# Two all-expert layers without engine loops, and a gather ring of twelve places

## The diff under test

The two all-expert layers lose their loops on TensorE, ScalarE, VectorE and in the queue that loads the gates; every wait then has a constant in place of an expression of the loop's counter. Waits, buffers and order within a chunk stay. The gathered tiles have twelve places instead of eight. Two semaphores of the attention layer are now shared with earlier ones, which keeps the number of semaphores.

```diff
-GATHER_RING, SCATTER_RING, COMBINE_RING = 8, 4, 4
+GATHER_RING, SCATTER_RING, COMBINE_RING = 12, 4, 4
...
-            with sp.Fori(1, NCH // 2) as c:
-                for u in range(2):
-                    sp.wait_ge(gate_scaled, c * (2 * E) + (m.q0 + CREDIT - (1 - u) * E))
-                    gates_load(sp, m, u, bass.ds(c * (2 * CH) + u * CH, CH))
+            for i in range(2, NCH):
+                sp.wait_ge(gate_scaled, m.q0 + CREDIT + (i - 1) * E)
+                gates_load(sp, m, i % 2, slice(i * CH, (i + 1) * CH))
...
         def experts_pe(pe, m):
...
-            with pe.Fori(0, NCH // 2) as c:
-                for q in range(2 * E):
-                    hidden(c, q // E, q % E, 0)
-                    if q:
-                        result(c, q - 1)
-                    for n in range(1, M):
-                        hidden(c, q // E, q % E, n)
-                result(c, 2 * E - 1)
+            for q in range(NCH * E):
+                hidden(q)
+                if q:
+                    result(q - 1)
+            result(NCH * E - 1)
 
         def experts_act(act, m):
-            M = m.M
-            with act.Fori(0, NCH // 2) as c:
-                for q in range(2 * E):
...
+            for q in range(NCH * E):
+                act.wait_ge(hidden_ready, m.g0 + q + 1)
+                act.wait_ge(gate_scaled, m.q0 + q + 1)
+                nc.scalar.activation(hid[:, q % 2, 0], ps[q % BANKS][:], ACT.Gelu, bias=m.b1[:, q % E, 0:1]).then_inc(hid_ready, 1)
...
         def experts_dve(dve, m):
-            M = m.M
-            with dve.Fori(0, NCH // 2) as c:
-                for q in range(2 * E):
...
+            for q in range(NCH * E):
+                scale_dve(dve, m, q)
+                if q:
+                    add_dve(dve, m, q - 1)
+            add_dve(dve, m, NCH * E - 1)
...
         def dense_pe(pe, m):
             norm_done(pe, m.s)
-            with pe.Fori(0, NCH // 2) as c:
-                for q in range(2 * E + 2):
...
+            for q in range(NCH * E + 2):
+                if q < NCH * E:
+                    pe.wait_ge(hid_ready, m.g0 + q + 1 + BANKS - CREDIT)
+                    nc.tensor.matmul(ps[q % 2][:], m.w[0][:, q % E, :], chunk(flat, q // E), start=True, stop=True).then_inc(hidden_ready, 1)
...
         def dense_act(act, m):
             act.wait_ge(m.bn_ready, 1)
-            with act.Fori(0, NCH // 2) as c:
-                for q in range(2 * E + 1):
...
+            for q in range(NCH * E + 1):
...
         def dense_dve(dve, m):
-            with dve.Fori(0, NCH // 2) as c:
-                for q in range(2 * E):
...
+            for q in range(NCH * E):
+                scale_dve(dve, m, q)
+                if q:
+                    add_dve(dve, m, q - 1)
+            add_dve(dve, m, NCH * E - 1)
...
-            q4.feat, q4.v_done, q4.ones = sem("attn_feat"), sem("attn_v_done"), sem("attn_ones")
-            q4.kv_ready, q4.kv_sb, q4.out_ready = sem("attn_kv_ready"), sem("attn_kv_sb"), sem("attn_out")
+            q4.feat, q4.v_done = sem("attn_feat"), sem("attn_v_done")
+            q4.kv_sb, q4.out_ready = sem("attn_kv_sb"), sem("attn_out")
...
+        q4.ones, q4.kv_ready = Signal(d.padded, 1), Signal(d.zeroed, 1)
```

More of the change, by code:

```diff
@@ L604, in experts_pe @@
             norm_done(pe, m.s)
[L606 to L619, removed]
@@ L621, in experts_pe @@
-            with pe.Fori(0, NCH // 2) as c:
-                for q in range(2 * E):
-                    hidden(c, q // E, q % E, 0)
-                    if q:
-                        result(c, q - 1)
-                    for n in range(1, M):
-                        hidden(c, q // E, q % E, n)
-                result(c, 2 * E - 1)
-        def experts_act(act, m):
-            M = m.M
-            with act.Fori(0, NCH // 2) as c:
-                for q in range(2 * E):
[L634 to L639, removed]
@@ L641, in scale_dve, with hidden, result @@
-        def scale_dve(dve, m, c, q):
+            def hidden(q):
+                pe.wait_ge(hid_ready, m.g0 + q + 1)
+                nc.tensor.matmul(ps[q % BANKS][:], m.w1[:, q % E, :], chunk(flat, q // E), start=True, stop=True).then_inc(hidden_ready, 1)
+            def result(q):
+                pe.wait_ge(gate_scaled, m.q0 + q + 1)
+                pe.wait_ge(hid_ready, m.g0 + q + 1 + BANKS)
+                nc.tensor.matmul(ps[6 + q % 2][:], m.w2[:, q % E, 0, :], hid[:, q % 2, 0, :], start=True, stop=True).then_inc(y_ready, 1)
@@ new lines, in experts_pe, with scale_dve @@
+            for q in range(NCH * E):
[3 more added lines that the diff above has]
+            result(NCH * E - 1)
+        def experts_act(act, m):
+            for q in range(NCH * E):
+                act.wait_ge(hidden_ready, m.g0 + q + 1)
+                act.wait_ge(gate_scaled, m.q0 + q + 1)
+                nc.scalar.activation(hid[:, q % 2, 0], ps[q % BANKS][:], ACT.Gelu, bias=m.b1[:, q % E, 0:1]).then_inc(hid_ready, 1)
+        def scale_dve(dve, m, q):
+            i, e = q // E, q % E
@@ L643, in scale_dve @@
             for n, (half, lo, hi) in enumerate(GATE_PARTS):
-                if (half, lo) == (q // E, q % E):
-                    if m.kind == "dense":
+                if (half, lo) == (i % 2, e):
+                    if m.kind != "dense":
+                        dve.wait_ge(gates_in[n], m.gates_in0 + 16 * (i // 2 + 1))
+                    elif i < 2:
                         dve.wait_ge(gates_in[n], m.gates_in0 + 16)
-                    else:
-                        dve.wait_ge(gates_in[n], c * 16 + (m.gates_in0 + 16))
@@ L649, in scale_dve @@
-            dve.wait_ge(y_ready, c * (2 * E) + (m.q0 + q + 1))
-            dve.wait_ge(added[m.s], c * (2 * E) + (q + 1))
-            u, e = q // E, q % E
-            b2 = m.bo if m.kind == "dense" else m.b2
[L653 to L656, removed]
@@ L657, in scale_dve, with add_dve @@
-            ins.then_inc(gate_scaled, 1)
-        def add_dve(dve, m, c, q):
-            dve.wait_ge(gate_scaled, c * (2 * E) + (m.q0 + q + 1 + CREDIT))
+            dve.wait_ge(y_ready, m.q0 + q + 1)
+            dve.wait_ge(added[m.s], q + 1)
+            b2 = m.bo if m.kind == "dense" else m.b2
+            nc.vector.scalar_tensor_tensor(scaled[:, q % 2], ps[6 + q % 2][:], b2[:, e:e + 1], gate_bc[:, i % 2, e, :], ALU.add, ALU.mult).then_inc(gate_scaled, 1)
+        def add_dve(dve, m, q):
+            dve.wait_ge(gate_scaled, m.q0 + q + 1 + CREDIT)
@@ L662, in add_dve @@
             if q % E:
-                dve.wait_ge(added[m.s], c * (2 * E) + (q + CREDIT))
-            xi = xT[:, bass.ds(c * (2 * CH) + (q // E) * CH, CH)]
+                dve.wait_ge(added[m.s], q + CREDIT)
+            xi = chunk(xT, q // E)
             nc.vector.tensor_tensor(xi, xi, scaled[:, q % 2], ALU.add).then_inc(added[m.s], 1)
         def experts_dve(dve, m):
-            M = m.M
-            with dve.Fori(0, NCH // 2) as c:
-                for q in range(2 * E):
[L671 to L677, removed]
+            for q in range(NCH * E):
+                scale_dve(dve, m, q)
+                if q:
+                    add_dve(dve, m, q - 1)
@@ new lines, in dense_pe @@
+            for q in range(NCH * E + 2):
+                if q < NCH * E:
+                    pe.wait_ge(hid_ready, m.g0 + q + 1 + BANKS - CREDIT)
+                    nc.tensor.matmul(ps[q % 2][:], m.w[0][:, q % E, :], chunk(flat, q // E), start=True, stop=True).then_inc(hidden_ready, 1)
+                if 1 <= q <= NCH * E:
+                    r = q - 1
+                    pe.wait_ge(hid_ready, m.g0 + r + 1 + BANKS)
+                    pe.wait_ge(m.act2, r + 1)
+                    nc.tensor.matmul(ps[2 + r % 2][:], m.w[1][:, r % E, :], hid[:, r % 2, 0, :], start=True, stop=True).then_inc(m.hidden2, 1)
+                if q >= 2:
+                    r = q - 2
+                    pe.wait_ge(m.act2, r + 1 + CREDIT)
+                    pe.wait_ge(gate_scaled, m.q0 + r + 1)
+                    nc.tensor.matmul(ps[6 + r % 2][:], m.w[2][:, r % E, :], hid[:, r % 2, 1, :], start=True, stop=True).then_inc(y_ready, 1)
@@ L1153, in dense_dve @@
-        def dense_dve(dve, m):
-            with dve.Fori(0, NCH // 2) as c:
-                for q in range(2 * E):
[L1156 to L1159, removed]
+            for q in range(NCH * E + 1):
+                if q < NCH * E:
+                    e = q % E
+                    act.wait_ge(hidden_ready, m.g0 + q + 1)
+                    act.wait_ge(m.act2, q + 1)
+                    nc.scalar.activation(hid[:, q % 2, 0], ps[q % 2][:], ACT.Relu, bias=m.bn_bias[:, 0, e:e + 1], scale=m.bn_scale[:, 0, e:e + 1]).then_inc(hid_ready, 1)
+                if q:
+                    r, e = q - 1, (q - 1) % E
+                    act.wait_ge(m.hidden2, r + 1)
+                    act.wait_ge(gate_scaled, m.q0 + r + 1)
```

(17 more changed lines are left out.)

## The computation

```python
# second pair: top 2 of 8 by softmax, all others get a gate of zero
for e in range(E):
    h = gelu(tokens @ w1[e] + b1[e])          # 128 -> 128
    y = h @ w2[e] + b2[e]                     # 128 -> 128
    out = out + combine[:, e:e + 1] * y
# third pair: a softmax over all experts, from the mean over the batch
h = relu(bn(einsum('bfd,edh->bfeh', x, W1) + b1))
h = relu(bn(einsum('bfeh,ehk->bfek', h, W2) + b2))
y = einsum('bfeh,ehd->bfed', h, Wo) + bo
return einsum('bfed,fe->bfd', y, w)
# first and fourth pair: top 2 of 8; hidden 341 (gated silu) and 512 (gelu)
```

## The kernel as it stood

| | before |
|---|---|
| median of three runs | 1501.07 us (1496.75 to 1501.87) |
| profiled execution: time / span | 1504.58 / 1502.8 us |
| TensorE busy | 1178.3 us (78%) |
| VectorE / ScalarE / GpSimd busy | 817.1 / 724.0 / 595.8 us |
| GpSimd gathers of the sparse layers (L967) | x142, 137.8 us |
| GpSimd scatters of the sparse layers (L972) | x142, 143.5 us |
| matmuls of the all-expert layers (L612, L618; L1127, L1132, L1137) | 67.5, 67.9; 66.6, 65.9, 65.8 us |
| instruction queues (q8, q14) | 45 and 46 packets |

### Profiler output for the unedited kernel

The page is one execution under the profiler, slowest core; times in us unless marked ns, Lnnn a source line. Parts: engine busy times, 40 slices in busy tenths (PEclk is TensorE's granted clock), DMA queues, the critical chain, the costliest instruction groups (busy, mean ns, idle before and its releaser), DMA issues.

```text
span 1502.8 us, 19722 instructions
## 1 busy us (share of the span) xinstructions
PE 1178.3 (78%) x5315; PEld 725.0 (48%) x5315; DVE 817.1 (54%) x1961; ACT 724.0 (48%) x1548; POOL 595.8 (40%) x605
## 2 busy tenths in 40 slices
PE   7475767664676999967599978699997786899994
PEld 2354545544455766643334445344442345566663
DVE  2897687777766333336567735355454337433333
ACT  5444433433355444437334466555657355454543
POOL 4777777777303777750000001000000000577773
PEclk9687778766587999989799999799998896799996
DMA  7778778769310111146575500210001101111115
GB/s 209 228 229 272 233 251 270 224 204 308 116 56 24 50 52 49 50 115 181 141 173 144 87 1 1 70 43 0 0 0 70 57 1 56 36 49 51 52 51 173
DMA packets 118058, 164.48 MB, mean 109 GB/s; under 512 B 23764, under 2 KB 81256, under 8 KB 117485
## 3 DMA queue, kind: packets, MB, share of 16 engines
q0 software_dynamic: 32128, 93.24, 20.1%
q1 hardware_dynamic: 85551, 69.60, 17.0%
q10 hardware_dynamic: 288, 0.52, 0.1%
HBM read 143.68 MB, written 20.54 MB: 109 GB/s over the span
## 4 chain that ended last, share of the span: by engine, by line
PE 42%; POOL 20%; DVE 13%; issue 11%; DMA 7%; ACT 6%; SPq 0%; DVEq 0%; ACTq 0%; POOLq 0%
POOL arena L2360 12%; POOL arena L967 4%; PE bank L1127 4%; PE bank L843 4%; PE bank L1137 4%; DMA arena<-x_rows,sparse_index 3%; PE bank L1132 3%; PE bank L860 3%; PE bank L618 3%; POOL y_rows L972 3%; PE bank L612 3%; DVE spare L2091 3%; PE bank L226 3%; PE bank L237 2%; PE bank L851 2%
## 5 line engine op out<-in xcount | busy, mean ns | idle before, releaser
L2360 POOL DMA_INDIRECT arena<-quad_table,index x256 | 251.6, 983 | 88.0 <-issue 74.3
L2091 DVE SCALAR_TENSOR_TENSOR spare<-arena,corner,spare 128x128 f32<-128x128 f32 x768 | 225.8, 348 | 75.6 <-ACT spare L1645 68.6
L967 POOL DMA_INDIRECT arena<-x_rows,sparse_index x142 | 137.8, 971 | 225.4 <-DVE sparse_index L823 182.7
L843 PE MATMUL bank<-wbig,arena 128*128 x426 | 170.2, 509 | 0.0
L972 POOL DMA_INDIRECT y_rows<-scaled,sparse_index x142 | 143.5, 1011 | 58.1 <-issue 39.3
L1541 PE MATMUL bank<-hid,deform_w 128*128 128x128 f32 x558 | 114.7, 391 | 43.4 <-ACT hid L1655 43.4
L1645 ACT ACTIVATE spare<-arena,corner 128x128 f32<-128x128 f32 x256 | 85.1, 394 | 106.4 <-DMA arena<-quad_table,index 82.4
L860 PE MATMUL bank<-wbig,hid 128*128 (+1 forms) x994 | 134.5, 275 | 0.0
L1541 PEld LDWEIGHTS bank<-hid,deform_w 128*128 128x128 f32 x558 | 107.1, 296 | 53.6 <-ACT hid L1655 53.6
L1535 PE MATMUL bank<-ident,spare 128*128 128x128 f32 x279 | 57.0, 336 | 94.0 <-DVE spare L2091 93.8
L860 PEld LDWEIGHTS bank<-wbig,hid 128*128 128x128 f32 (+1 forms) x994 | 122.1, 192 | 0.4 <-issue 0.2
(11 more groups left out here) (329 smaller groups left out, 2230.6 us busy)
## 6 DMA issues: line engine op xcount, KB each, us to landing
arena<-gates_dram SPq DMA_DIRECT2D x5, 2048.0 KB, 14.4
arena<-gates_dram SPq DMA_DIRECT2D x5, 1280.0 KB, 13.1
wbig<-_L_conv_embedding_inputs SPq DMA_DIRECT2D x16, 392.0 KB, 6.7
quad_table<-rowmaj SPq DMA_DIRECT2D x16, 256.0 KB, 4.9
arena<-quad_table,index POOLq DMA_INDIRECT x256, 3.8
x_rows<-rowmaj SPq DMA_DIRECT2D x16, 256.0 KB, 2.3
xpad<-y_rows SPq DMA_DIRECT2D x16, 256.0 KB, 3.3
flat<-y_rows SPq DMA_DIRECT2D x16, 256.0 KB, 3.8
```

The source lines that it names most:

```text
L843: mm = nc.tensor.matmul(ps[1 + 2 * part + j % 2][:, 0:wide], t_.x[:, j % 2], wbig[:, at], start=True, stop=True)
L967: nc.gpsimd.indirect_dma_start(out=t_.xin[:, j % GATHER_RING], out_offset=None, in_=m.x_rows, in_offset=row).then_inc(t_.gathered[j % GATH ...
L2091: ins = nc.vector.scalar_tensor_tensor(dst, src, w, dst, ALU.mult, ALU.add)
L2360: nc.gpsimd.indirect_dma_start(out=quads(u, k), out_offset=None, in_=d.table[t // IT], in_offset=row).then_inc(d.gathered[u][k // 3], 16)
```

## On the chip

Change in run time: -1.0%.

The changed kernel takes 1485.09 us (median of four runs, 1484.66 to 1489.0) against 1501.47 us for the kernel before in the same comparison: a ratio of 0.990, 95% interval 0.9878 to 0.9921, or 12 to 18 us less. The profiled execution took 1489.0 us, its span is 1486.9 us.

What follows compares the result with a forecast made beforehand. The prediction took TensorE to bound the all-expert layers and GpSimd most of the sparse tile stages. It summed 1501 − 4 (turns) − 7 (GpSimd's waits) = 1490, and said 1491 us, range 1484 to 1500.

Steps and rivals of the forecast that it cites:

- The limits.: TensorE limits both all-expert layers, its chain breaking only at turns; GpSimd limits most of the sparse tile stages.
- Three turns in each all-expert layer lie on the path, about 4 us in all.: All-expert layers: turns of 0.62 us in the first and 0.8 in the other vanish, about 4 us.
- The body: All-expert layers: the work inside a loop pass does not get faster.
- Four more gathers fill GpSimd's wait before the first scatter.: Start of the sparse tile stages: four more gathers fill the wait of 3.58 us and its counterpart.
- Results have only four places, which hold TensorE to the pace of the scatters.: Sparse tile stages: four result places hold TensorE to the scatters' pace, so not all 18.8 us return.
- Of the waits, 4 us come back in the first sparse layer and 3 in the last.: Sparse layers: of GpSimd's waits for results, 4 us return in the first and 3 in the last.
- The 18.8 us: Sparse layers: GpSimd's waits for results, 7.9 + 10.9 us, what twelve places can return.
- The sum, 1490 to 1491 us.: Whole kernel: 1501 − 4 − 7 = 1490, stated as 1491 us for what the stages' ends may take back.
- Straight code has to be fetched, which might stall the engines.: All-expert layers written out: their code must be fetched, which might stall the engines; no size given.

Runs made afterwards that it cites:

- the ring alone: Kernel before, loops kept, gathered tiles raised from eight to twelve places, plus the two shared semaphores: 1495.94 us, ratio 0.9956; repeated, 1494.38 us, ratio 0.9952.

## Review

### Why the prediction was right, and which terms were mis-sized

The main cause of the gain is that two kinds of waits on the engine that limits a stage went away. GpSimd, which limits the sparse tile stages, no longer waits for the first result: with twelve places it issues four more gathers in that time. With twelve places but only eight gathers ahead of the first scatter, the wait of 3.58 us was back and the kernel took 1493.08 us instead of 1485.09 (ratios 0.9941 and 0.990). And TensorE, which limits the all-expert layers, no longer runs dry at the turn of a loop: sixteen experts of the second layer take 41.20 us where a pass took 41.98, and with the straight code (the layers written out, without loops) but only eight places the kernel took 1496.19 us against 1502.98. Each part alone measured a ratio of 0.9956; both together measured 0.990 in one comparison and 0.9919 in another.

- *The limits.* TensorE as the limit of the all-expert layers, GpSimd as that of the sparse tile stages: shown. In the changed kernel the matmuls of the first all-expert layer keep 1.717 us per expert over eighteen experts, and GpSimd's operations follow each other with 0.30 us between them.
- *Three turns in each all-expert layer lie on the path, about 4 us in all.* Right in size. The two layers took 122.0 to 123.6 and 169.2 to 169.8 us with loops, in three traces, and 120.0 to 122.0 and 166.8 to 166.9 without, in five: about 1.6 and 2.7 us. The body did not get faster; sixteen experts of the second layer take 41.20 us where a pass took 41.98. Three such turns are 2.3 us of the 2.7; the other 0.4 was not placed. The timed gain of the straight code, 6.6 us alone (4.4 to 8.7) and 5 us on top of the ring, is not less than that. The prediction did not say what a turn consists of. The timeline of the kernel before shows one in the first layer:

```profile
801.89 2.07 PE L618 MATMUL bank<-hid,xpad 128*128 128x512 f32 x4
...
803.78 1.28 ACT L639 ACT_TABLE_LOAD   x1 [1.00 <-DVE scaled L656]
803.79 1.88 PE L612 MATMUL bank<-flat,xpad 128*128 x4
...
805.07 1.32 ACT L639 ACTIVATE hid<-bank,moe_b 128x512 f32<-128x512 f32 x2
...
805.81 1.12 PE L618 MATMUL bank<-hid,xpad 128*128 128x512 f32 x2
```

Inside a pass the first matmul of an expert (L612) stands ahead of the second one of the expert before it (L618). At the turn the last two second matmuls stand together and the next two first ones come after them, so TensorE waits there for ScalarE's activations. In this layer ScalarE also loads its table again at the head of each pass: four loads of 1.28 us with the loop, one in the straight code. Within a pass an activation starts 1.06 us after its first matmul (at 802.09 and 801.03 us), at the turn 1.28 us after it (805.07 and 803.79). By this estimate the load is 0.2 us of a turn's 0.6; no run took it away alone. The second layer has no such load, and its turn costs 0.8 us.

- *Four more gathers fill GpSimd's wait before the first scatter.* Right: in both sparse layers the first scatter follows the twelfth gather after 0.30 us, where it had waited 3.58 and 4.15 us.
- *Results have only four places, which hold TensorE to the pace of the scatters.* Right as a mechanism: VectorE's operations that write the results waited 83.9 and 32.1 us for landed scatters, and with eight places these waits vanished and the last sparse stage fell from 186.7 to 182.7 us. Had the end of that stage been TensorE's own pace, it would have stayed.
- *Of the waits, 4 us come back in the first sparse layer and 3 in the last.* This is the term that was mis-sized. The stages shortened by 6.1 and 4.4 us, 10.5 instead of 7. In the first layer the four result places were taken to keep about half of the 7.9 us of waits; there they fell to 2.3 us, and the stage ran at GpSimd's own pace (142 operations, 183.0 us). The four places cost time only in the last layer. The 18.8 us that were taken as the most to be had were read too high: they count the 0.30 us that stand before each of GpSimd's operations in any case. Without these, the waits for results were 6.4 us (five of them) and 8.5 us (eight), and 0.5 us (six) and 4.3 us (ten) were left, so 5.9 and 4.2 us went away, nearly all of what the stages became shorter by.
- *The sum, 1490 to 1491 us.* It came out a little high, by the term above. The median was 1485.09 in one comparison and 1489.07 in the other, by the ratios 15 and 12 us less where 11 were summed. The stages account for 14.8 us (6.1 + 4.4 in the sparse, 1.6 + 2.7 in the others).
- *Straight code has to be fetched, which might stall the engines.* No such stall showed. The instruction queues fetched 49 and 51 packets instead of 45 and 46, and TensorE's waits for ScalarE in the first all-expert layer are 5.6 us against 5.0. The Trainium skill, "Runtime: NRT & Kernel Launch", section "Instruction fetch mechanics", says that the next page of straight code is fetched while the current one runs, that a taken branch to a target outside the pages held breaks this, and that this is one reason why kernels prefer full unrolling. That the straight code ran no slower here agrees with it. That a fetch is what a turn costs is not shown: the chain at a turn goes through VectorE's scaling and ScalarE's activation (and its table load in the first layer), and the pieces that it cannot place are 0.02 to 0.18 us each.

What stays open is the exact share of the two parts. By the stage lengths the ring gives about 10 us and the straight code about 4. By the times the ring alone gave 7 us in each of two comparisons (intervals 4 to 9 and 4.5 to 10), both short of those 10, and the straight code 5 to 7. Some of the ring's gain may be given back after its last stage: from the last scatter to the end of the span the two traces with eight places show 28.0 and 29.6 us, the six with twelve 29.5 to 30.8. A single trace per kernel doesn't settle that.

The granted clock blurs the shares too. A run's time goes with the clock that TensorE was granted on average over the run, for one kernel too: in one comparison the kernel before took 1506.5 us at 0.861 and 1499.86 us at 0.869. The straight code alone ran at 0.874 on average, the kernel before beside it at 0.867. A straight line through the 56 runs with a recorded clock, with a level for each kernel and comparison, gives 3.9 us less per 0.01 of clock, give or take 1.3. This is an estimate, and by it, at one clock, the ring alone is worth about 6 us in one comparison and 9 in the other, and the straight code alone 3 to 4. In the same way eight result places, which took 4.0 us from the last stage but did not change the median (ratio 0.9898 against 0.990), come out 3 to 5 us faster than four; runs at a like clock would have to show it. Whether a kernel sets its mean clock itself is open.

### What to carry to other kernels

Where an engine issues prefetches and then alternates them with stores, size the ring by its idle time before the first store divided by the time of one prefetch (here 3.3 and 3.9 us over 1.25 us, three to four more places; only eight and twelve places were run), and then look which ring holds the others next: here it became that of the results. A loop over a stage that saturates an engine costs time at each turn where a pass finishes its last item before the next pass starts its first; it is read as the time of a pass less the steady time of one item times their number. It was 0.6 and 0.8 us here, and writing the code out gave it back. And look for what a pass does again at its head, here a table load.

### What the runs showed of the hardware

TensorE's clock also differs between the kernels in code that the change does not touch. After the second all-expert layer all kernels run the same instructions; the chain's first two pairs of matmuls of the following norm took, before,

```profile
1154.31 2.06 PE bank L1874 x2
...
1159.08 2.09 PE bank L1874 x2
```

and in the changed kernel

```profile
1142.61 1.61 PE bank L1845 x2
...
1146.92 1.14 PE bank L1845 x2
```

The same stretches and the 4 us ahead of them by windows (length, then busy time of TensorE, weight loads, VectorE, ScalarE, GpSimd, then granted clock, DMA share and GB/s), before

```profile
1150.00:1154.00 4.00, 0.83 (x2) 0.00 (x1) 2.21 (x12) 3.04 (x6) 0.00 (x0) 0.85 0.00 0
1154.00:1158.00 4.00, 3.69 (x4) 1.18 (x4) 0.69 (x1) 1.53 (x4) 0.00 (x0) 0.50 0.00 0
1158.00:1162.00 4.00, 2.99 (x5) 1.01 (x4) 2.10 (x4) 2.87 (x6) 0.62 (x1) 0.50 0.00 0
```

and changed

```profile
1138.30:1142.30 4.00, 0.83 (x2) 0.00 (x0) 2.21 (x12) 3.04 (x6) 0.00 (x0) 1.00 0.00 0
1142.30:1146.30 4.00, 3.30 (x4) 0.96 (x4) 1.05 (x2) 1.98 (x5) 0.00 (x0) 0.60 0.00 0
1146.30:1150.30 4.00, 2.25 (x4) 0.59 (x4) 2.65 (x5) 3.79 (x8) 1.23 (x2) 0.98 0.01 2
```

TensorE had been mostly idle ahead of both (0.83 us busy in the 4 us before). There the granted clock averaged 0.85 before and 1.00 in the changed kernel. Over the two windows that follow it was 0.50 before, the lower of its two levels (1.2 GHz), and averaged 0.60 and 0.98 after: in the kernel before it had fallen earlier and rose later. The two pairs together are 1.4 us of the changed kernel's gain in these two traces.

This goes with the kernel. In the three traces with loops the first pair took 2.06 us, in the five with straight code 1.48 to 1.61. The second took 2.09 us in the loops and also in the two straight kernels that issue eight gathers ahead, and 1.14 us in the three straight traces that issue twelve. The Trainium skill, "TensorE: Matmul & The Clock Gate", Part 1, calls the point of the rise variable from run to run; here the two traces of the changed kernel differ by 0.05 us in these pairs, and the two of the ring alone not at all. Why the clock stays up longer behind the straight code is not shown.

Ahead of any change the clock does vary from run to run. From the start of the span to the first gather of the first sparse layer the eight traces took 462.5 to 469.6 us, at a mean granted clock of 0.77 and 0.75; the two traces of the ring alone, on two chips, took 469.6 and 464.9 us. That is more than some of the terms above, so the lengths of single stages say more here than one trace's whole span.
